# A two-layer graph network on one core: 14 kept units instead of 15, 15 gathered groups instead of 10, VectorE's unit loop written out

## The diff under test

`UNITS` goes from 15 to 14, so 70 groups are counted and kept and 15 groups are gathered in each later stage (a batch of three halves; a graph that fits needs one batch, as before). On VectorE the units 3 to 11 are written out rather than looped, with units known when the program is built. The batch's one-hots are made at the head of each later stage and, after each batch, again for the next; the moving of the windows (`prepare`) now works on the batch just done and comes after it, in place of `move` on all groups. The banks of the transposes after stage 1, the batch's semaphores and ScalarE's last unit follow suit.

```diff
 UNIT = 5
-UNITS = 15
+UNITS = 14
 KEPT = UNITS * UNIT
 PIECES = 5
 PIECE = BLOCKS // PIECES
...
         applied_ps = [psum[:, c, 0:UNIT * CW].rearrange("p (g w) -> p g w", g=UNIT) for c in range(BANKS)]
         batch_ps = [psum[:FEAT, BANKS + k, 0:UNIT * CW].rearrange("p (g w) -> p g w", g=UNIT) for k in range(HALVES)]
-        TURN_BANKS = [[0, 1, 2, 3, 4, 5, 6], [5, 6, 7, 3, 4, 0, 1]]
+        TURN_BANKS = [[0, 1, 2, 3, 4, 5, 6], [6, 7, 2, 3, 4, 0, 1]]
         x_in_s = sem("x_in_s")
...
         batch_sums = [sem(f"batch_sums{ph}") for ph in (1, 2)]
         late_added = [sem(f"late_added{ph}") for ph in (1, 2)]
         batch_src_ready = [sem(f"batch_src_ready{ph}") for ph in (1, 2)]
-        batch_in = [[sem(f"batch_in{ph}{k}") for k in range(BATCH // 2)] for ph in (1, 2)]
+        batch_in = [[sem(f"batch_in{ph}{k}") for k in range(HALVES)] for ph in (1, 2)]
         batch_hot_ready = [sem(f"batch_hot_ready{ph}") for ph in (1, 2)]
         batch_free = [sem(f"batch_free{ph}") for ph in (1, 2)]
         batch_summed = [sem(f"batch_summed{ph}") for ph in (1, 2)]
...
         def nothing(group):
             pass
-        def over_units(eng, unit, middle, before=BEFORE):
-            for u in range(BANKS):
-                unit(u, u, False)
-            with eng.Fori(1, BEFORE // BANKS) as r:
-                for c in range(BANKS):
-                    unit(eng.snap(r * BANKS + c), c, True)
+        def over_units(eng, unit, middle, before=BEFORE, unrolled=False):
+            for u in range(BEFORE if unrolled else BANKS):
+                unit(u, u % BANKS, u >= BANKS)
+            if not unrolled:
+                with eng.Fori(1, BEFORE // BANKS) as r:
+                    for c in range(BANKS):
+                        unit(eng.snap(r * BANKS + c), c, True)
             for u in range(BEFORE, UNITS):
                 if u == before:
                     middle()
                 unit(u, u % BANKS, True)
+            if before == UNITS:
+                middle()
         def of_block(t, b):
...
                         pool.indirect_dma_start(
                             out=batch_rows[:, t // GROUP, t % GROUP, :], out_offset=None, in_=tables[ph],
                             in_offset=bass.IndirectOffsetOnAxis(ap=batch_src[:, t:t + 1], axis=0),
-                        ).then_inc(batch_in[ph - 1][t // (2 * GROUP)], 16)
+                        ).then_inc(batch_in[ph - 1][t // (UNIT * GROUP)], 16)
                 over_batches(pool, n_pass, gather_batch)
...
                     if b % TURNED == TURNED - 1:
                         last.then_inc(sums_turned[k], 1)
-            turn_needs = {3: 1, 5: ADDS, 6: 2 * ADDS}
+            turn_needs = {2: 1, 5: ADDS, 6: 2 * ADDS}
             turn_h(0)
             n_pass = passes(pe)
             pe.wait_ge(par_in, PAR_IN)
...
                         if ph == 2:
                             pe.wait_ge(y_left, 1)
                         for g in range(BATCH):
-                            if g % 2 == 0:
-                                pe.wait_ge(batch_in[ph - 1][g // 2], nb * (2 * GROUP * 16))
                             if g % UNIT == 0:
+                                pe.wait_ge(batch_in[ph - 1][g // UNIT], nb * (UNIT * GROUP * 16))
                                 pe.wait_ge(batch_added[ph - 1], nb * HALVES)
                             for tiles, off, w in QS:
                                 for t in tiles:
...
                                                             start=(t == tiles[0]), stop=(t == tiles[-1]))
                             if g % UNIT == UNIT - 1:
                                 last.then_inc(batch_summed[ph - 1], 1)
-                        pe.wait_ge(batch_summed[ph - 1], nb * HALVES + 1)
+                        pe.wait_ge(batch_summed[ph - 1], nb * HALVES + (HALVES - 1))
                         pe.nop(nofuse=True).then_inc(batch_free[ph - 1], 1)
-                    pe.nop(nofuse=True).then_inc(batch_summed[ph - 1], 1)
+                    pe.nop(nofuse=True).then_inc(batch_summed[ph - 1], HALVES - 1)
                     over_units(pe, apply, lambda sum_batch=sum_batch: over_batches(pe, n_pass, sum_batch), BEFORE + 1)
                     if ph == 1:
                         turn_h(1)
...
                             got = psum[:TILE, Y_BANK + p, 0:PIECE * 2 * FEAT].rearrange("p (b f) -> p b f", f=2 * FEAT)
                             last = vec.tensor_tensor(x[:, a:z, :], x[:, a:z, :], got[:, :, FEAT:2 * FEAT], ALU.add)
                         last.then_inc(y_left, 1)
-                    vec.tensor_copy(rel[:, :, :], rel0[:, :, :])
+                    vec.tensor_copy(rel[:, FRONT + KEPT:, :], rel0[:, FRONT + KEPT:, :])
+                    for a, z, w in split:
+                        vec.tensor_scalar(rel[:, 0:FRONT + KEPT, a:z], rel0[:, 0:FRONT + KEPT, a:z], float(w), None,
+                                          ALU.subtract)
                     done(vec.tensor_copy(q_base[:, FRONT:, :], base0[0:1, 1:1 + NQ, :].rearrange("o q g -> o g q")))
+                    for a, z, w in ((0, 2, MOST_W), (2, 3, LEAST_W)):
+                        last = vec.tensor_scalar(q_base[:, FRONT:FRONT + KEPT, a:z], q_base[:, FRONT:FRONT + KEPT, a:z],
+                                                 float(w), float(NODES), ALU.add, ALU.min)
+                    done(last)
+                    def make_hots(v, ph=ph):
+                        for a, z, w in split:
+                            last = vec.tensor_tensor(
+                                batch_hot[:, :, a:z, 0:w],
+                                iota[:TILE, 0:w].unsqueeze(1).unsqueeze(1).to_broadcast([TILE, BATCH, z - a, w]),
+                                rel[:, bass.ds(v * BATCH, BATCH), a:z].unsqueeze(3).to_broadcast([TILE, BATCH, z - a, w]),
+                                ALU.is_equal)
+                        last.then_inc(batch_hot_ready[ph - 1], 1)
+                    MOVES = 7
+                    dve.nop(nofuse=True).then_inc(moved[ph - 1], MOVES)
+                    make_hots(BATCHES - 1)
                     dve.nop(nofuse=True).then_inc(batch_free[ph - 1], 1)
                     dve.nop(nofuse=True).then_inc(batch_sums[ph - 1],
                                                             (BATCHES - 1) * HALVES * ADDS)
...
                     def batch(v, nb, ph=ph, add_window=add_window, half_place=half_place, half_column=half_column):
-                        dve.wait_ge(batch_free[ph - 1], nb)
-                        for a, z, w in split:
-                            last = vec.tensor_tensor(
-                                batch_hot[:, :, a:z, 0:w],
-                                iota[:TILE, 0:w].unsqueeze(1).unsqueeze(1).to_broadcast([TILE, BATCH, z - a, w]),
-                                rel[:, bass.ds(v * BATCH, BATCH), a:z].unsqueeze(3).to_broadcast([TILE, BATCH, z - a, w]),
-                                ALU.is_equal)
-                        last.then_inc(batch_hot_ready[ph - 1], 1)
                         dve.wait_ge(sums_added[ph - 1], BEFORE * ADDS)
                         for k in range(HALVES):
                             before = dve.snap(nb * (HALVES * ADDS) + ((BATCHES - 2) * HALVES + k) * ADDS)
...
                             dve.wait_ge(batch_sums[ph - 1], before + ADDS)
                             dve.nop(nofuse=True).then_inc(batch_added[ph - 1], 1)
-                    def move(j, ph=ph, pack_pairs=pack_pairs):
+                    def prepare(v, nb, ph=ph, make_hots=make_hots):
+                        mine = rel[:, bass.ds(v * BATCH, BATCH), :]
                         for a, z, w in split:
-                            vec.tensor_scalar(rel[:, :, a:z], rel[:, :, a:z], float(w), None, ALU.subtract
+                            vec.tensor_scalar(mine[:, :, a:z], mine[:, :, a:z], float(w), None, ALU.subtract
                                               ).then_inc(moved[ph - 1], 1)
+                        ours = q_base[:, bass.ds(v * BATCH, BATCH), :]
                         for a, z, w in ((0, 2, MOST_W), (2, 3, LEAST_W)):
-                            vec.tensor_scalar(q_base[:, :, a:z], q_base[:, :, a:z], float(w), float(NODES), ALU.add,
+                            vec.tensor_scalar(ours[:, :, a:z], ours[:, :, a:z], float(w), float(NODES), ALU.add,
                                               ALU.min).then_inc(moved[ph - 1], 1)
-                        dve.wait_ge(moved[ph - 1], j * 7 + 4)
-                        count = [4]
-                        def then(ins):
-                            count[0] += 1
-                            ins.then_inc(moved[ph - 1], 1)
-                            dve.wait_ge(moved[ph - 1], j * 7 + count[0])
-                        pack_pairs(then)
-                    def middle(batch=batch, move=move):
-                        over_batches(dve, n_pass, batch, move)
-                    over_units(dve, unit, middle)
+                        first_move = dve.snap(nb * MOVES)
```

(22 more changed lines are left out.)

## The computation

```python
# 3125 nodes x 32 features, 53125 edges sorted by dst
h = relu(layernorm(x))
# layer 0: per edge, a weight matrix from its features, times the source node's features, summed by dst
w = (relu(edge_feat @ W1 + b1) @ W2 + b2).reshape(e, 4, 8, 8)
x = x + segment_sum(messages(h[src], edge_sh, w), dst) + h * si          # stage 0 here
h = relu(layernorm(x))
# layer 1: two mean aggregations over the same edges
def sage(x, Wl, b, Wr):
    return segment_sum(x[src], dst) / max(deg, 1) @ Wl + b + x @ Wr
x = x + sage(relu(sage(h, W1_l, b1, W1_r)), W2_l, b2, W2_r)              # stages 1 and 2 here
```

## Baseline

| what | value |
|---|---|
| median of three runs | 989.02 us |
| profiled execution, its own time | 986.4 us |
| its span | 984.7 us |
| busy: PE, DVE, ACT, POOL | 642.6, 719.0, 622.2, 548.0 us |
| the chain that ended last | DVE 45%, issue 22%, DVEq 17%, PE 10%, ACT 4% |
| column one-hots in VectorE (line 1127) | 375 x 347 ns, five for each kept group |
| making the batch's one-hots (line 1275, stage 1) | 1.19 us |
| the batch's gathers (line 528) | 100 x 944 ns; 17 begin in 660 to 680 us of the span |
| ScalarE's widening (line 690) | 150 x 1271 ns, five for each unit and stage |

### Its profile

The page is one execution under the profiler, slowest core; times in us unless marked ns, Lnnn a source line. Parts: engine busy times, 40 slices in busy tenths (PEclk is TensorE's granted clock), DMA queues, the critical chain, the costliest instruction groups (busy, mean ns, idle before and its releaser), DMA issues.

```text
span 984.7 us, 19174 instructions
## 1 busy us (share of the span) xinstructions
PE 642.6 (65%) x3836; PEld 401.7 (41%) x3837; DVE 719.0 (73%) x1942; ACT 622.2 (63%) x1470; POOL 548.0 (56%) x568
## 2 busy tenths in 40 slices
PE   2877788767778877668788777556536177554402
PEld 1644444434444444345444456334315053333402
DVE  5499999999999999999999997732233453223235
ACT  2278788787788787787788533596633129966200
POOL 2577777777777777777777773377100026750000
PEclk9579888999899899998898985786666568967565
DMA  3111111111111111111111110200000001000000
GB/s 108 27 26 26 24 26 25 22 25 25 22 26 25 22 25 25 22 26 25 22 25 28 26 23 5 70 14 14 4 0 1 1 5 23 14 10 0 2 0 17
DMA packets 27943, 21.12 MB, mean 21 GB/s; under 512 B 12490, under 2 KB 26965, under 8 KB 27800
## 3 DMA queue, kind: packets, MB, share of 16 engines
q0 software_dynamic: 16800, 8.64, 5.3%
q1 hardware_dynamic: 9724, 10.17, 4.1%
q10 hardware_dynamic: 1372, 1.82, 0.7%
HBM read 18.96 MB, written 1.61 MB: 21 GB/s over the span
## 4 chain that ended last, share of the span: by engine, by line
DVE 45%; issue 22%; DVEq 17%; PE 10%; ACT 4%; DMA 1%; ACTq 0%; SPq 0%
DVE column_hot L1127 9%; DVE prod L1093 9%; DVE prod L1091 6%; DVEq L1202 5%; DVEq L1228 4%; ACT piece L690 3%; DVE acc L1228 3%; DVE acc_odd L1228 3%; DVE msg L1103 2%; PE psum L867 2%; DVEq L1213 2%; DVE dprod L1065 2%; DVE prod L1089 2%; DVE acc L1058 2%; DVE factors L1074 1%
## 5 line engine op out<-in xcount | busy, mean ns | idle before, releaser
L500 POOL DMA_INDIRECT gath<-table,src_slot x425 | 436.8, 1028 | 154.9 <-issue 125.6
L690 ACT CAST piece<-adjacency 128x1300 bf16 (+1 forms) x150 | 178.3, 1271 | 44.0 <-PE psum L867 43.9
L867 PE MATMUL psum<-piece,parts 125*128 125x260 bf16 x750 | 134.7, 348 | 88.4 <-DVE acc L1228 56.9
L1103 DVE TENSOR_REDUCE msg<-prod 125x240 f32<-125x1920 f32 x85 | 181.8, 2139 | 1.0
L1228 DVE TENSOR_TENSOR acc<-acc,psum 96x20 f32 (+3 forms) x272 | 45.6, 168 | 172.9 <-PE psum L867 80.6
L642 ACT CAST adjacency<-psum 128x500 f32 (+3 forms) x225 | 114.2, 507 | 78.3 <-PE psum L811 78.2
L811 PE MATMUL psum<-column_hot,row_hot 125*128 125x500 bf16 (+1 forms) x375 | 123.1, 397 | 55.5 <-ACT adjacency L642 53.4
L797 PE MATMUL psum<-w,hid 64*125 64x256 f32 x850 | 155.3, 402 | 0.0
L867 PEld LDWEIGHTS psum<-piece,parts 125*128 125x128 bf16 x750 | 85.8, 122 | 136.4 <-ACT piece L690 43.4
L824 PE MATMUL psum<-hot,msg 125*96 125x48 f32 x850 | 95.7, 264 | 68.6 <-DVE acc L1058 43.2
L528 POOL DMA_INDIRECT batch_rows<-table,batch_src x100 | 94.4, 944 | 60.0 <-issue 29.9
(11 more groups left out here) (150 smaller groups left out, 627.9 us busy)
## 6 DMA issues: line engine op xcount, KB each, us to landing
gath<-table,src_slot POOLq DMA_INDIRECT x425
ef<-in_ef_t_dram SPq DMA_DIRECT2D x85, 46.9 KB
ef<-in_ef_t_dram SPq DMA_DIRECT2D x85, 31.2 KB
batch_rows<-table,batch_src POOLq DMA_INDIRECT x100, 2.3
table<-h ACTq DMA_DIRECT2D x3, 390.6 KB
inv_deg<-inv_row SPq DMA_DIRECT2D x1, 1171.9 KB, 7.0
sh_all<-in_sh_dram SPq DMA_DIRECT2D x1, 830.1 KB
x<-in_x_dram SPq DMA_DIRECT2D x1, 390.6 KB
```

Of the source, the lines that this page charges most:

```text
L500: pool.indirect_dma_start(out=gath[r][:, t, :], out_offset=None, in_=tables[0], in_offset=bass.IndirectOffsetOnAxis(ap=src_slot[r][:, t:t ...
L690: nc.scalar.copy(piece[p][:, :, :], adjacency[:, bass.ds(u * UNIT, UNIT), p * PIECE * CW: (p + 1) * PIECE * CW]).then_inc(act_pieces[ph - ...
L867: last = nc.tensor.matmul(applied_ps[c], parts[:, p * PIECE + b, :], piece[p][0:TILE, :, b * CW:(b + 1) * CW], start=(p == 0 and b == 0), ...
L1103: vec.tensor_reduce(msg[s][:, :, 0:SUMS].rearrange("p t (c o) -> p c t o", c=PATHS), prod[:, :, :, :, :], AX_X, ALU.add).then_inc(products ...
```

## Expected

The prediction took VectorE's instructions and register work to carry most of the chain: 989 - 5.5 (stage 0) - 26 (loop) - 15 (fifteenth unit) + 20 (third halves) + 10 (one-hots, window moving, heads) = 972 us, range 960 to 982.

## On the chip

The kernel now needs 2.4% less time.

The changed kernel takes 964.08 us (median of four runs, 963.66 to 964.16) against 987.06 us of the kernel before beside it: a ratio of 0.9761, 95% interval 0.9723 to 0.9798. The profiled execution took 964.14 us, its trace spans 962.4 us.

A forecast was written before the change was run, and what follows sets the result against it.

The forecast's parts named there:

- That a looped unit's register work lies on the path, 26 us for nine units in two stages: VectorE, units 3 to 11: loop register arithmetic costs about 1.45 us a unit (9.07 looped, 7.65 written out); about 26 us returned.
- That ScalarE's widening (6.4 us a unit) and TensorE do not take over: Units on ScalarE: five pieces of 1.271 us make 6.4 us a unit, so it should not become the bound.
- Stage 0, five more groups that are no longer counted, at 1.1 us each, 5.5 us in all: VectorE in stage 0: counted groups take 6.70 us, uncounted intervals 5.54; five more without counts save about 5.5 us.
- The fifteenth unit, 15 us, and the third half with the one-hots and the moving of windows, 30 us: VectorE, two stages: dropping a unit saves twice 7.65 us; third halves cost 20 us, one-hots, window moving and head instructions 10.
- the added 10 us beside them: VectorE, two stages: larger one-hots made twice, windows moved with register addresses and extra head instructions, about 5 us a stage.
- That the one-hots made after the batch cost their full 1.8 us: VectorE, later stages: one-hots for 15 groups cost about 1.8 us rather than 1.19 and are made twice a stage.
- That 75 gathers just arrive in time: Batch gathers: 75 at about 1.18 us need 88 us; VectorE reaches the batch some 90 us after its first add.
- The forecast from a base of 989 us: Whole kernel: the sum started from 989 us as the time before the change.

## Review

### Why the prediction came out nearly right

The main cause is the written-out units. A unit is five kept groups and a half five gathered ones; for each VectorE adds 15 result windows. With VectorE's units 3 to 11 written out in the kernel before, and nothing else changed, the time fell from 986.12 to 955.86 us; with the loop put back alone in the changed kernel it rose to 994.82 us. So the loop was worth 30 to 31 us, and the other parts of the change together cost 8 to 9 us. The forecast of 972 us was 8 us too high: the loop gave back some 5 us more than forecast, the third half and what goes with it cost some 4 us less, and the base was 2 us too high, while stage 0 gave some 2 us less.

- **That a looped unit's register work lies on the path, 26 us for nine units in two stages**: right in kind, too small in size. The written-out pace was read from units 0 to 3 as 7.65 us. Its last interval, 651.81 to 659.70 us, already holds the slower loads of the first looped unit. The other two, 7.53 and 7.54 us, are of the longer of the two lengths, 7.2 and 7.5 us, between which written-out units change. The pace is 7.36 us, where looped units follow each other at 9.07 us, so the loop cost 1.7 rather than 1.45 us a unit, and 30 us in all. Putting register values into the waits of the written-out units, without a loop, brought the changed kernel from 964.08 to 985.18 us, 21 us back: most of the cost is the waits on register values, each with a register addition ahead of it.
- **That ScalarE's widening (6.4 us a unit) and TensorE do not take over**: held. Units run at 7.4 us whether 14 or 15 are kept, and ScalarE's five pieces of 1.27 us stay below that. In the chain of waits from 660 to 700 us of the changed kernel TensorE has 7.4% and ScalarE no part.
- **Stage 0, five more groups that are no longer counted, at 1.1 us each, 5.5 us in all**: this step was too large, as far as the runs can tell. The profiled execution shows 3.4 us, and the end of stage 0 wanders more than that: its last add stands at 606.69, 612.46, 607.85 and 606.30 us in four kernels that keep 70 groups, at 610.02 and 611.12 us in two that keep 75. The nine uncounted intervals of the kernel before were taken as a pace (5.54 us), though GpSimd cannot hold it: its gathers begin 1.25 us apart, five to a group, 6.25 us. With the same stage 0 and only the later units written out, the nine took 5.72 us each, and the fourteen of the changed kernel take (598.80 - 518.20) / 14 = 5.76 us. Early in the uncounted stretch VectorE lives on gathers made ahead, then it waits for them or for TensorE. The gathers in the changed kernel (timeline of GpSimd):

```profile
574.39 0.94 POOL L503 DMA_INDIRECT gath<-table,src_slot  x1 [0.30 <-issue]
...
586.87 0.94 POOL L503 DMA_INDIRECT gath<-table,src_slot  x1 [0.30 <-issue]
```

  Ten gathers take 12.48 us. VectorE's waits between 516 and 605 us (engine, line, waited for: us in total, times, longest), first in the changed kernel, then in the run with the loop put back, where stage 0 is the same code:

```profile
DVE prod L1091 <- PE psum L800: 3.3, 4, 1.1
DVE acc L1060 <- PE psum L827: 1.9, 1, 1.9
DVE dprod L1067 <- DMA gath<-table,src_slot: 1.4, 2, 0.9
```

```profile
DVE dprod L1067 <- DMA gath<-table,src_slot: 11.2, 14, 1.1
```

  In the latter (its profiled execution took 1000.34 us, the median of its runs is 994.82) every one of the 14 intervals waited for its gather, and they took (604.58 - 516.68) / 14 = 6.28 us each. Where the gathers set the pace like this, a further uncounted group is worth 6.70 (the time of a counted group) - 6.25 = 0.45 us, not 1.1 us.
- **The fifteenth unit, 15 us, and the third half with the one-hots and the moving of windows, 30 us**: 14.8 us, and 24.1 us by the account of heads and batches (3.9 + 20.2), in which the faster last unit ahead of the batch hides about 2 us. The mechanism was right. The third halves of the two stages themselves cost about 20.6 us, as forecast; the added 10 us beside them were too high and came to 5.5 us. The one-hots were forecast at 1.8 us twice a stage instead of 1.19 us once, some 5 us in the two stages, and in sum that held: with them back in the batch the kernel took 958.67 instead of 964.08 us, so their new place costs 5 us. The moving of the windows, put at 2 to 3 us more a stage without a row for it, costs no more than before: from the end of the last half's adds to the packed places it is 1.79 us in both stages, against 2.01 and 2.02 us in the kernel before.
- **That the one-hots made after the batch cost their full 1.8 us**: they partly hide. After the batch, unit 12 starts 2.19 us after the one-hots end, where the same register loads left 3.56 us of idle time in the kernel before. The Trainium skill, page "Perfetto Trace Analysis", section "Sequencer Loop", says that the sequencer puts an engine instruction into a queue and goes on, while it executes control instructions itself; the trace agrees (2.19 against 3.56 us), and it would have the loads run while VectorE still makes one-hots.
- **That 75 gathers just arrive in time**: they did, but the sum was off and the room was larger. The 1.18 us a gather came from 17 starts within 20 us; back to back they start 1.25 us apart, and in stage 1 of the changed kernel the starts run from 630.34 to 723.15 us, 93 rather than 88 us. But TensorE sums each half as its own 25 gathers land. It was done with the first two at 712.6 us and with the third at 728.35 us, and VectorE begins to add the third at 749.66 us. TensorE, sent ahead by the early one-hots, stood 24.8 us waiting for gathers in the two stages. VectorE's idle time ahead of the batch was 8.72 us in stage 1 and 8.71 us in stage 2, and it was no shorter, 8.50 and 8.90 us, in the run with the loop put back, where the batch comes some 15 us later and TensorE waited 0.8 us for gathers.
- **The forecast from a base of 989 us** adds 2 us to the miss: the kernel before took 987.06 us beside the changed one.

Between the kernel before with all its units written out (955.86 us) and the changed kernel with the one-hots back in the batch (958.67 us) lies what the regrouping to 14 units and 15 gathered groups and the rewritten moving of windows cost. The traces of these two runs differ by 2.0 us in their spans: the batches take 20.6 us more, the units after them 14.9 us less, the heads of the stages 1.4 us more, and stage 0 ends 4.8 us sooner. The moving of windows has little part in it, as it adds the 1.4 us at the heads and saves 1.0 us after the batches. What stays open is the share of stage 0, whose end wanders by several us between runs of the same code.

### What to carry to other kernels

Where an engine's busy time is small but it still sets the pace, count the register instructions between its operations: a wait on a register plus a constant costs an addition per wait (here 14 waits on register values cost 1.1 us a unit), and writing out a loop whose bounds are known turns both waits and addresses into constants. Read the pace of a code form from intervals that lie wholly in that form. And a few fast iterations at the end of a stage are no pace when a slower producer has run ahead: divide the producer's time by its items first.

### What the runs showed of the hardware

Register work on VectorE's sequencer took longer than the engine's own work on these small operands. Loads of places and register arithmetic of the changed kernel (instructions of the place loads; count, then duration in ns as least, median, most):

```profile
L1204 DVEq TENSOR_LOAD <-steps_row x140: 297/303/317, 632.0 to 939.3; - x140
L1204 DVEq FUSED_REGOPS  x140: 183/183/197, 632.3 to 939.6; - x140
L1204 DVEq SEQ_ASSERT  x140: 23/23/23, 632.6 to 939.9; - x140
```

Five such loads take most of the 3.2 us ahead of 15 adds of 0.17 us; from 669.00 to 671.87 us the chain of waits in stage 1 runs through these loads. So even written out, 7.36 us of a unit hold only 2.5 us of adds.
